# Early transfers in another order, and the cluster rows of six chunks on another engine

**Trace summary.** How to read it: one execution, slowest core, us unless ns; L and a number is a source line. 1 busy time by engine, 2 the same in 40 slices (tenths; PEclk the granted TensorE clock), 3 DMA queues, 4 the chain that set the end, 5 groups by cost and what they waited for, 6 DMA issues and landing times.

```text
span 806.1 us, 13844 instructions
## 1 busy us (share of the span) xinstructions
PE 658.0 (82%) x4602; PEld 431.3 (54%) x4602; DVE 681.5 (85%) x883; ACT 420.1 (52%) x910; POOL 595.8 (74%) x371
## 2 busy tenths in 40 slices
PE   2734976579888799987989888998879888989992
PEld 1523754345565555555656555655646555655661
DVE  5868856699999999999999999999979999997120
ACT  1323665675565456655556555655636555652320
POOL 3728810057788899898988989998888889898442
PEclk9965988679999899999999999999989999999997
DMA  7972659999846744754584466548436643432231
GB/s 208 370 284 91 194 182 304 313 276 256 189 110 131 151 92 106 162 125 93 119 178 100 90 156 145 105 106 175 113 68 153 147 103 81 107 66 40 46 43 24
DMA packets 66275, 116.97 MB, mean 145 GB/s; under 512 B 12104, under 2 KB 46496, under 8 KB 64160
## 3 DMA queue, kind: packets, MB, share of 16 engines
q1 hardware_dynamic: 44048, 88.78, 39.3%
q0 software_dynamic: 19824, 27.16, 19.8%
q10 hardware_dynamic: 2336, 0.15, 0.2%
HBM read 80.78 MB, written 35.27 MB: 144 GB/s over the span
## 4 chain that ended last, share of the span: by engine, by line
DVE 39%; POOL 23%; issue 13%; PE 11%; DMA 10%; ACT 2%; another core or an unknown queue 1%; SPq 0%; DVEq 0%; POOLq 0%; ACTq 0%
DVE ring L965 20%; POOL ring L461 11%; DVE pb L956 10%; DMA out_dram<-pool,tab 6%; POOL out_dram L455 4%; POOL out_dram L448 4%; DVE pool L997 2%; POOL pool L441 2%; PE py L1215 2%; DMA ring<-in_L_attn_x_dram 2%; DMA ring<-xs_d 2%; POOL w2x L424 1%; PE fb L1204 1%; PE fa L1204 1%; PE py L1152 1%
## 5 line engine op out<-in xcount | busy, mean ns | idle before, releaser
L461 POOL TENSOR_TENSOR ring<-ring,bc 128x1024 f32<-128x1024 f32 (+1 forms) x127 | 305.8, 2425 | 28.5 <-DVE state L972 25.2
L965 DVE TENSOR_TENSOR_SCAN ring<-ring,state,pb 128x512 f32<-128x512 f32 x256 | 313.8, 1267 | 5.0 <-ACT ring L608 0.5
L608 ACT ACTIVATE ring<-late,aneg 128x512 f32<-128x512 f32 x256 | 164.5, 726 | 0.0
L956 DVE TENSOR_TENSOR pb<-fb,bc 128x1024 f32<-128x1024 f32 x128 | 157.3, 1229 | 2.2
L1215 PE MATMUL py<-w2x,pool 128*128 x568 | 143.6, 399 | 0.0
L448 POOL DMA_INDIRECT out_dram<-pool,tab x71 | 113.5, 1599 | 37.4 <-ACT pool L687 12.5
L1204 PE MATMUL fa<-w,pool 128*128 x284 | 135.5, 600 | 1.8 <-ACT pool L668 1.8
L1204 PE MATMUL fb<-w,pool 128*128 x284 | 134.8, 598 | 0.7 <-DVE pool L1000 0.7
L441 POOL DMA_INDIRECT pool<-xn_d,tab x71 | 71.3, 1004 | 77.0 <-PE fb L1092 34.2
L1215 PEld LDWEIGHTS py<-w2x,pool 128*128 128x128 f32 x568 | 109.8, 204 | 13.4
L1137 PE MATMUL py<-ring,fold 128*32 128x128 f32 x2048 | 70.7, 280 | 27.7 <-POOL ring L461 27.6
(11 more groups left out here) (211 smaller groups left out, 724.9 us busy)
## 6 DMA issues: line engine op xcount, KB each, us to landing
late<-dd_d SPq DMA_DIRECT2D x256, 128.0 KB
bc<-bc_d SPq DMA_DIRECT2D x64, 256.0 KB
w<-in_L_ffn_w_dram SPq DMA_DIRECT2D x16, 512.0 KB, 7.7
ring<-in_L_attn_x_dram SPq DMA_DIRECT2D x8, 512.0 KB, 4.5
out_dram<-ring SPq DMA_DIRECT2D x8, 512.0 KB, 6.9
xn_d<-w2x SPq DMA_DIRECT2D x8, 512.0 KB, 8.3
dd_d<-pool SPq DMA_DIRECT2D x8, 512.0 KB, 5.2
dd_d<-ring SPq DMA_DIRECT2D x8, 512.0 KB, 5.7
```

The costliest lines, as they stand in the source:

```text
L461: return po.tensor_tensor(r, r, bc[:, u // G % 2, 1, states, :].rearrange("p n c -> p (n c)"), ALU.mult)
L608: ins = ac.activation(ring[:, u % RING, n, :], dd[:, u % 2, 0, :], ACT.Exp, scale=aneg[:, NH * g + n:NH * g + n + 1])
L956: ve.tensor_tensor(pb[:, :].rearrange("p (n c) -> p n c", n=2), pd[:, :].rearrange("p (o c) -> p o c", o=1).to_broadcast([P, 2, CH]), bc[: ...
L965: ve.tensor_tensor_scan(r, r, pb[:, CH * m:CH * m + CH], state[:, NH * g + n:NH * g + n + 1], ALU.mult, ALU.add).then_inc(S["scan_done"], 1)
```

**Timings so far.**

| what | before |
|---|---|
| median of three runs | 809.93 us |
| profiled execution | 807.84 us, span 806.1 us |
| busy: TensorE, VectorE, ScalarE, GpSimd | 658.0, 681.5, 420.1, 595.8 us |
| DMA moved | 116.97 MB, mean 145 GB/s |
| chain that ended last | VectorE 39%, GpSimd 23%, issue 13%, TensorE 11%, DMA 10% |

**Reference program.**

```
xn  = layernorm(x)
# attention branch
buckets  = argmax over 8 clusters of the normalized product of xn and means
sort_idx = stable argsort(buckets);  xs = xn[sort_idx]
x_dbl    = xs @ x_proj.T  ->  dts (32), B (16), C (16);  C += prompt of the token's cluster
delta    = softplus(dts @ dt_w.T + dt_b)
h_t = exp(delta_t * A) * h_(t-1) + (delta_t * u_t) * B_t     # 256 channels x 16 states
y_t = sum over states of h_t * C_t, + D * u_t;  y = y[inverse of sort_idx]
# expert branch
top 2 of 8 experts by xn @ w_gate, softmax of the two logits
e(t) = (silu(t @ w1[e]) * (t @ w3[e])) @ w2[e]
out = x + y + weighted sum of the two experts
```

**Modification.**

`EARLY` goes from 2 to 1. The B and C rows of the first chunk of scans are loaded in pass 0 of SyncE's chunk loop, all four quarters at once (8 transfers of 256 KB, 2 MB), rather than one quarter a pass in passes 2 to 5; they wait for the expert table, for which `etab_ready` is new. Expert 0's `w3` (512 KB) is loaded at the start of pass 1, behind a wait for all eight `invert` products, and its `w2` (512 KB) later in the same pass. Expert 1 moves from pass 3 to unit 2. Experts 2 to 7, of which each had a unit of its own (units 2 to 7), go to units 2 (expert 2) and 3 (experts 3 to 7). The first two `load_dd` move from pass 4 to pass 6, the first of them ahead of that pass's `store_dd`. GpSimd makes the cluster rows of chunks 2 to 7 with three instructions each, after the scatters; VectorE keeps those of chunks 0 and 1.

```diff
-EARLY = 2
+EARLY = 1
...
             for c in range(NCH):
+                if c == 1:
+                    sp.wait_ge(S["inv_step"], NGRP)
+                    load_up(0, w3, w3_in)
                 if c + 3 < NCH:
                     load_sorted(c + 3)
-                if c + 1 < NCH:
-                    store_bc(c + 1)
-                store_dd(c)
-                if c == 2:
-                    sp.wait_ge(S["bc_put0"], 32)
-                    sp.wait_ge(S["tab_ready"], 1)
+                if c == 1:
                     for h in range(2):
                         sp.wait_ge(S[f"xs_put{h}"], 16 * NT // BATCH)
                     sp.wait_ge(S["xn_put"], 16 * (NCH + 1))
-                    sp.wait_ge(S["inv_step"], NGRP)
-                if 2 <= c < 2 + EARLY:
-                    load_up(c - 2, w3, w3_in)
-                    load_down(c - 2)
-                if c == 4:
+                    load_down(0)
+                if c + 1 < NCH:
+                    store_bc(c + 1)
+                if c == 0:
+                    sp.wait_ge(S["bc_put0"], 32)
+                    sp.wait_ge(S["etab_ready"], 1)
+                    for q in range(P // DG):
+                        load_bc(0, q)
+                if c == NCH - 2:
                     for h in range(KC):
                         sp.wait_ge(S[f"dd_put0{h}"], 16)
                     load_dd(0)
+                store_dd(c)
+                if c == NCH - 2:
                     load_dd(1)
-                if 2 <= c < 2 + P // DG:
-                    load_bc(0, c - 2)
 
             for u in range(UNITS):
                 c, g = u // G, u % G
                 if u >= 2:
                     load_dd(u)
-                if c == 0 and EARLY <= g:
-                    load_up(g, w3, w3_in)
-                    load_down(g)
+                if u == 2:
+                    sp.wait_ge(S["tab_ready"], 1)
+                for e in {2: range(EARLY, 3), 3: range(3, E)}.get(u, ()):
+                    load_up(e, w3, w3_in)
+                    load_down(e)
...
+            po.wait_ge(S["limits_ready"], 1)
+            po.wait_ge(S["pr_os"], 2)
+            for c in range(2, NCH):
+                po.wait_ge(S["pr_x"], c - 1)
+                po.tensor_scalar(over, iota512[:, :], hi_c[:, c:c + 1], None, ALU.is_ge).then_inc(S["over_step"], 1)
+                po.tensor_scalar(prep[c % 2]["osort"], iota512[:, :], lo_c[:, c:c + 1], None, ALU.is_ge).then_inc(S["over_step"], 1)
+                po.wait_ge(S["over_step"], 2 * (c - 1))
+                po.tensor_tensor(prep[c % 2]["osort"], prep[c % 2]["osort"], over, ALU.subtract).then_inc(S["pr_os"], 1)
+                po.wait_ge(S["pr_os"], c + 1)
...
+            ve.engine_nop().then_inc(S["limits_ready"], 1)
...
             def cluster_rows(c):
 
-                if c >= 2:
-                    ve.wait_ge(S["pr_x"], c - 1)
...
                 if c == 0:
                     expert_table()
-                if c + 2 < NCH:
-                    cluster_rows(c + 2)
...
-                link(ve.tensor_copy(etab[:, :], etf))
+                ve.tensor_copy(etab[:, :], etf).then_inc(S["etab_ready"], 1)
```

More of the change, by code:

```diff
@@ L221, in program @@
         ln_tr ln_ev ln_mm ln_lgt ln_back skip_ready acc_put pool_const dve_const small_tr small_cp cp_ready norm_sq
-        norm_sqrt norm_ready sqrt_v sqrt_done chain masks_ready ranks_ready gap_ready exp_gap probs_ready pos_ready
-        ffn_pos_ready pool_step xs_put0 xs_put1 oh_a_done oh_e_done oh_b_done oh_p_done inv_step tab_ready aneg_exp xs_in0 xs_in1 pr_tr pr_ut pr_os pr_x
+        norm_sqrt norm_ready sqrt_v sqrt_done chain masks_ready ranks_ready gap_ready exp_gap probs_ready limits_ready over_step pos_ready
+        ffn_pos_ready pool_step xs_put0 xs_put1 oh_a_done oh_e_done oh_b_done oh_p_done inv_step etab_ready tab_ready aneg_exp xs_in0 xs_in1 pr_tr pr_ut pr_os pr_x
         pr_xd pr_dp0 pr_dp1 pr_dh0 pr_dh1 pr_ab pr_ex pr_ln pr_de pr_du bc_put0 bc_put1 dd_put00 dd_put01 dd_put10
```

**Forecast.** The prediction took the kernel to be bound around the change by the transfer queue, not an engine. It summed 809.9 - 11 (transfers) - 1 (cluster rows) + 2 (stall) to about 800 us, range 794 to 806.

**Effect.** New time over old: 0.9965, so close to no change.

Changed, the kernel takes 805.88 us (median of 21 runs, 799.44 to 812.11) against 808.26 us before (21 runs, 805.09 to 812.01): ratio 0.9965, interval 0.995 to 0.9981. It is faster by about 2.8 us, where 9.9 us were forecast, although the time itself lies near the upper end of the forecast range. An execution more than 1.5% above the shortest of its kernel counts as slow and is left out of the ratios: here the profiled one, of 812.11 us, the longest of the 21. A second trace of the same kernel, shown with the first experiment, is of an execution near the median (805.4 us).

The account below looks back on a forecast made before the run.

Parts of the forecast that it names:

- 12 us of gain: Prologue: 11 us from moving transfers out of the busy DMA time, 1 us from cluster rows leaving VectorE.
- I count 2 us of stall: Behind the prologue: 5 MB of experts ahead of the fifth unit's delta rows, about 21 us, stall 2 us.
- Its own rival case: Prologue gains nothing, expert burst starves units 4 and 5 of some 6 us: 816 us; slower given 0.05.
- takes about 4 MB out of the full stretch: Prologue from 120 us, DMA 0.94 busy: 4 MB moved before or behind it, some 13 us at 304 GB/s.
- I expect 1 to 3 us of spill: Before 120 us: fifth chunk's rows wait behind the last inverting product and expert 0's first half, costing 1 to 3 us.
- The turn of the last chunk's rows: End of the prologue: TensorE's last turn of sorted rows comes at 133 to 134 us rather than 144.50.
- The cluster rows: 1 us forecast: Prologue: moving these rows, some 1.2 us a chunk on VectorE, to GpSimd mostly shortens waits; counted as 1 us.
- That the shift carries to the end: Steady loop behind the prologue: unchanged, so the earlier start should last to the kernel's end.

Follow-up runs that it names:

- the first experiment: The changed kernel run once more as it stands, for a second trace and time: median 804.28 us, ratio 0.9947 to the kernel before.

**Why the prediction was wrong.**

**The main cause: the burst of experts gives back half or more of what the early transfers bring.** With experts 3 to 7 loaded one per unit again and all else of the change kept, the kernel took 798.02 us, ratio 0.989, against 0.9947 for the changed kernel in the same session; with VectorE also making the cluster rows in both kernels the ratios were 0.9899 and 0.9986 (two sessions, each beside its own runs of the kernel before). The change without its burst is thus worth about 1% (8 to 9 us), and the burst takes 4.6 to 7.0 us of it. In the two traces of the changed kernel (the first of an execution of 812.11 us, the second of 805.4 us) the fifth unit took 8.3 and 7.1 us more than the other units' 8.89 us; in both traces with spread loads, nothing. The forecast had 12 us of gain (11 from the transfers, 1 from the cluster rows) and 2 us of stall: the stall cost 2.6 to 5.0 us more than that, and the rest of the change brought 3 to 4 us less.

**The step that failed: "I count 2 us of stall".** The mechanism was forecast and its size was not. The prediction set the 5 MB of experts 3 to 7 at 248 GB/s, 21 us, against a lookahead of two units, some 18 us. Its own rival case had some 6 us of starving, near what came, but together with a prologue that gains nothing. Three things were missing.

- It let the request for the fifth unit's delta rows go out on time. SyncE itself was held up: its pushes of expert loads took up to 3.41 us each where they take 0.43 us in a short queue, and the request went out 16.95 us after the first unit's end, against 7.1 us with spread loads, so 9.9 us late.
- The queue held expert 1 and 2 as well, and not only the five. With the burst alone put into the kernel before, which has 1 MB less in it, the request went out 13.1 us after the first unit's end, the stall was 3.6 us and the time did not change measurably (ratio 1.0016, 0.9988 to 1.0044). That the megabyte makes the whole difference was not tried. The rate was not at fault: from 154 to 188 us of the second trace the DMA moved 302 GB/s in the mean.
- Rows that land are not yet a unit that starts: ScalarE's exponentials and copies took 4.8 us from the first use of the rows to VectorE's first product.

Late by 9.9, 13.4 us to land and 4.8 us of ScalarE make 28.1 us from the time at which the rows could have been asked for (164.9 us) to the fifth unit's first product at 192.9 us; VectorE's last instruction of the unit before started at 184.49 us. In the kernel before, the next product starts 1.39 us behind such an instruction (178.03 and 179.42 us), which here would be 185.9 us: 7.0 us were lost.

With spread loads the rows also took long, 11.6 us from the request at 171.17 us to ScalarE's first use at 182.72 us, which was 4.7 us sooner than the fifth unit's start at 192.16 us required. So the 7.0 us are 9.9 us of late request and 1.8 us of longer landing, less those 4.7 us. The DMA share was 0.98 to 1.08 in each stretch from 150 to 190 us of the second trace, so the held-up SyncE and the slow landing are best read as two sides of one full queue. Whether a request sent earlier would have brought the rows sooner was not tried.

The Trainium skill, page "DMA: Bandwidth & Descriptors", section "Queues, rings and completion order", says that SyncE's transfers share one row of rings and that each DMA engine takes its descriptors in ring order. The second trace agrees with it: the 512 KB of delta rows, asked for at 174.76 us behind the experts, were used only at 188.16 us.

**The prologue: 12 us forecast, 3.6 to 11.3 us seen.** That the change takes about 4 MB out of the full stretch was a right step: with the first chunk's B and C rows (2 of the 4 MB) put back to where they were and the burst left in, the time was that of before (ratio 1.0005, 0.58% above the changed kernel). The first unit in single traces shows this less well, as it was 7.0 us early in that kernel's trace too. Five traces with the early transfers gave 3.6, 11.3, 5.1, 9.6 and 6.5 us, 7.2 in the mean, so "I expect 1 to 3 us of spill" was too low.

The turn of the last chunk's rows was forecast at 133 to 134 us. In the five traces it started at 144.43, 136.66, 142.46, 138.40 and 141.54 us, against 144.50 us before: 0.1 to 7.8 us earlier, not 11. In the first and the second trace of the changed kernel:

```profile
144.43 2.05 PE L1104 MATMUL pb<-ident,ring 128*128 128x128 f32 x16
136.66 2.05 PE L1104 MATMUL pb<-ident,ring 128*128 128x128 f32 x16 [0.19 <-DMA ring<-xs_d]
```

Another 3.0 to 3.5 us came from behind that turn, which the forecast did not count: from its start to the first unit's end it took 21.1 to 21.6 us rather than 24.6. The turn alone took 2.05 us in place of 3.78, and the granted clock of its stretch was 0.91 to 1.00 rather than 0.66 (1.00 is 2.4 GHz, 0.50 is 1.2 GHz). That the second trace's 11.3 us come near the 12 forecast is therefore partly luck: 7.8 us are the earlier turn, and 3.5 us a term that the sum did not have.

The fifth chunk's rows land late in front of an idle TensorE, and in the first trace the granted clock was 0.64 behind that wait (120 to 130 us), in the second 1.00. The second trace's stretches, for which those of the first are shown with the result:

```profile
120.00:130.00 10.00, 8.54 (x62) 5.85 (x64) 9.14 (x13) 7.10 (x15) 8.38 (x7) 1.00 0.95 348
130.00:140.00 10.00, 9.71 (x72) 6.16 (x70) 9.86 (x15) 9.25 (x18) 7.60 (x6) 1.00 0.79 281
```

ScalarE's copies of the turned rows of the fifth and sixth chunk in the first trace:

```profile
127.38 0.58 ACT L574 COPY ring<-fa 128x512 f32<-128x512 f32 x1 [6.06 <-PE fb L1104]
136.51 1.07 ACT L574 COPY ring<-pb 128x512 f32<-128x512 f32 x2 [2.28 <-PE pb L1104]
```

and in the second:

```profile
123.17 0.59 ACT L574 COPY ring<-fa 128x512 f32<-128x512 f32 x1 [1.95 <-PE fb L1104]
128.50 1.07 ACT L574 COPY ring<-pb 128x512 f32<-128x512 f32 x2 [0.34 <-PE pb L1104]
```

Late rows put the fifth chunk 4.2 us apart in the two traces, and the step to the sixth was 9.1 us at the lower clock, 5.3 us at the higher one. Over the five traces the mean granted clock from 120 to 140 us was 1.00, 0.92, 0.75, 0.66 and 0.66 where the first unit was 11.3, 9.6, 6.5, 5.1 and 3.6 us early: a lower clock went with a smaller gain, and the forecast had no term for it. That it is the cause, or that late rows and clock are the whole spread between executions, was not tried.

**The cluster rows: 1 us forecast, not measurable.** The two pairs of kernels that differ by them alone stand at 0.9947 and 0.9986, and at 0.989 and 0.9899, each with overlapping intervals. In the traces VectorE saves 7.2 us and pays 4.8 us back, as other instructions of its own take longer while GpSimd makes the rows; the prediction did not count that.

**That the shift carries to the end** held to about 1 us in all traces but one. In the second trace of the changed kernel the ninth unit ended 3.4 us ahead of before, and the span 2.4 us; with spread loads and VectorE's rows 6.5 us became 5.4 us. In the trace with the first chunk's B and C rows put back the ninth unit ended only 0.5 us ahead, but the span 3.7 us; why is open.

**What to carry to other kernels.**

Loads that nothing needs soon are best issued one at a time between the loads that are on the clock: here five experts in a row held up 512 KB that the scans waited for, and its request went out 9.9 us late. One expert per unit, with all else of the change kept, caused no stall at the fifth unit. The lookahead of a prefetch ends where its first consumer must start, not where the unit begins, and it starts when the issuing engine gets to the request, not when its conditions are met. When a transfer is moved out of a full stretch, the room it goes to has its own urgent transfers: look for which load stands behind it there, as the fifth chunk's rows did here (a wait of 10.27 us in the first trace).

**Not expected of the hardware.**

- SyncE's own time to push a 512 KB load grew from 0.43 to 3.63 us when many stood in its queue. The engine that issues was held up by it, and with it the request behind in program order.
- GpSimd's three instructions on 8 partitions slow VectorE's on 128: in the changed kernel's second trace one of its products of two tiles took 1352 ns in the mean (four of them) where it takes 692 ns with VectorE making the rows itself, a copy of 128x4 numbers 460 ns where it takes 162. The Trainium skill, page "SBUF — State Buffer", section "Who interferes with whom", says that a VectorE instruction with two inputs in SBUF contends with a GpSimd instruction that reads SBUF. The trace agrees for the products; why only some of VectorE's instructions grew was not tried.
- The fifth chunk was turned at a granted clock of 0.64 in one trace of the changed kernel and 1.00 in another (120 to 130 us), after TensorE had stood idle 4.25 and 1.88 us for its rows; with spread loads, which differ only behind the prologue, it was 0.55 after 1.51 us (1.00 is 2.4 GHz, 0.50 is 1.2 GHz). So the wait's length in the trace did not tell whether the clock fell.
